# Fewer changes of TensorE's tile shape: scores beside value product, mask row and gate network on the full array

**Profile.** One profiled execution on the slowest core, in us unless ns is written; L12 is line 12 of the kernel. 1 busy time (PEld: TensorE's weight loads), 2 busy tenths in 40 slices (PEclk: granted clock), 3 DMA queues, 4 the chain that ended last, 5 costly groups with the idle time before them and its releaser, 6 DMA issues.

```text
span 815.7 us, 18272 instructions; the slowest of 8 cores (807.3 to 815.7 us)
## 1 busy us (share of the span) xinstructions
PE 739.7 (91%) x5769; PEld 610.3 (75%) x5769; DVE 533.4 (65%) x1404; ACT 363.9 (45%) x759; POOL 131.8 (16%) x216
## 2 busy tenths in 40 slices
PE   4998999989999899999999996988999999987675
PEld 2776899878887799997888874875677777766443
DVE  2897467698888476663434335745877777686674
ACT  2676333265656322224343433435666565653111
POOL 3210242200000122210000015620000000002330
PEclk9999899999999999999999998999999999996655
DMA  7930000000000110000000000000000000000000
GB/s 193 328 116 2 2 1 2 2 1 2 1 2 1 51 55 1 3 1 2 2 1 2 1 2 0 2 0 2 2 1 2 1 2 1 2 1 1 0 14 13
DMA packets 4228, 16.69 MB, mean 20 GB/s; under 512 B 540, under 2 KB 3165, under 8 KB 3370
## 3 DMA queue, kind: packets, MB, share of 16 engines
q1 hardware_dynamic: 3994, 15.46, 6.1%
q10 hardware_dynamic: 144, 0.08, 0.0%
HBM read 15.01 MB, written 0.52 MB: 19 GB/s over the span
## 4 chain that ended last, share of the span: by engine, by line
PE 79%; issue 7%; DVE 7%; ACT 4%; POOL 2%; DMA 0%; DVEq 0%; ACTq 0%; POOLq 0%
PE banks L1036 10%; PE banks L1048 7%; PE banks L292 6%; PE banks L214 4%; PE banks L232 4%; PE banks L714 4%; PE banks L757 3%; PE banks L218 3%; PE banks L270 3%; PE banks L221 3%; PE banks L319 2%; PE banks L315 2%; PE banks L734 2%; PE banks L1621 2%; PE banks L698 2%
## 5 line engine op out<-in xcount | busy, mean ns | idle before, releaser
L1036 PE MATMUL banks<-part_xn_t,w 128*128 128x128 f32 x768 | 103.7, 279 | 0.3 <-DVE part_h L1135 0.3
L64 POOL TENSOR_SCALAR rstd<-moments 128x1 f32<-128x1 f32 x72 | 14.3, 198 | 541.5 <-DVE moments L58 541.1
L1036 PEld LDWEIGHTS banks<-part_xn_t,w 128*128 128x128 f32 x768 | 95.1, 195 | 1.4 <-issue 1.4
L292 PE MATMUL banks<-constants,part_probs 128*77 128x128 f32 (+1 forms) x512 | 74.3, 283 | 2.1 <-DVE part_probs L509 1.9
L1048 PE MATMUL banks<-w,part_h 128*128 128x128 f32 x512 | 75.3, 280 | 0.1
L501 DVE TENSOR_REDUCE part_total<-part_probs 128x8 f32<-128x616 f32 (+1 forms) x64 | 57.2, 894 | 23.6 <-ACT part_probs L436 22.8
L292 PEld LDWEIGHTS banks<-constants,part_probs 128*77 128x77 f32 (+1 forms) x512 | 61.6, 152 | 12.7 <-issue 11.9
L1048 PEld LDWEIGHTS banks<-w,part_h 128*128 128x128 f32 x512 | 64.8, 192 | 2.0 <-issue 1.4
L436 ACT ACTIVATE part_probs<-part_probs 128x616 f32<-128x616 f32 (+1 forms) x64 | 51.2, 800 | 30.3 <-DVE part_probs L589 29.9
L927 POOL TENSOR_TENSOR r_ex<-constants,r_shifted 128x8 f32<-128x8 f32 (+1 forms) x24 | 50.0, 2081 | 80.8 <-DVE r_shifted L923 80.8
L1148 DVE SCALAR_TENSOR_TENSOR x_all<-banks,part_gates,x_all 128x128 f32<-128x128 f32 x128 | 44.4, 347 | 25.2 <-PE banks L1048 20.8
(11 more groups left out here) (224 smaller groups left out, 1519.2 us busy)
## 6 DMA issues: line engine op xcount, KB each, us to landing
w<-in_w SPq DMA_DIRECT2D x1, 3076.0 KB, 24.8
w<-in_w SPq DMA_DIRECT2D x1, 2064.0 KB, 13.6
w<-in_w SPq DMA_DIRECT2D x1, 2060.0 KB, 16.0
w<-in_w SPq DMA_DIRECT2D x1, 2049.5 KB, 30.4
w<-in_w SPq DMA_DIRECT2D x1, 2049.0 KB, 8.5
w<-in_w SPq DMA_DIRECT2D x1, 1160.0 KB, 32.3
x_all<-in_x SPq DMA_DIRECT2D x4, 128.0 KB, 8.6
out_x<-x_all SPq DMA_DIRECT2D x4, 128.0 KB, 1.8
```

What stands on the lines that cost most here:

```text
L292: last = nc.tensor.transpose(pt[part][0:height, j * 128:(j + 1) * 128], p[:, r, keys], k.ident)
L1036: last = nc.tensor.matmul(up[n % UPS][:, j * 128:(j + 1) * 128], w_in[:, col:col + 128], xn_t[b % 2][:, :], start=True, stop=True)
```

**Timings so far.**

| | before |
|---|---|
| time, median of 3 runs | 817.57 us (817.08 to 818.54) |
| span of the profiled execution | 815.7 us (slowest core; cores 807.3 to 815.7) |
| PE busy | 739.7 us, 91% |
| DVE busy | 533.4 us, 65% |
| ACT busy | 363.9 us, 45% |
| POOL busy | 131.8 us, 16% |
| chain that ended last | PE 79%, issue 7%, DVE 7%, ACT 4%, POOL 2% |

**Reference program.**

```python
# L0_ffn: gate network
g = jax.nn.gelu(xt @ wg1 + bg1, approximate=False)     # 128 -> 32
logits = g @ wg2                                       # 32 -> 8
probs = jax.nn.softmax(logits, axis=-1)
...
# L2_xattn: tanh attention, 16 heads of 64, one null key
q = jnp.tanh(q); k = jnp.tanh(k)
attn = jax.nn.softmax(jnp.einsum('bhid,bhjd->bhij', q, k) * scale, axis=-1)
out = jnp.einsum('bhij,bhjd->bhid', attn, v)
...
# L3_xattn: latent attention, 16 heads of 64, keys = 77 context rows + 128 own rows
sim = jnp.einsum('bhqd,bhfd->bhqf', q, k)
sim = sim - jax.lax.stop_gradient(jnp.max(sim, axis=-1, keepdims=True))
sim = jnp.where(kv_mask, sim, -jnp.inf)
out = jnp.einsum('bhqf,bhfd->bhqd', jax.nn.softmax(sim, axis=-1), v)
```

**Modification.** Three parts. In the latent attention (layer 3) the scores move behind slot 2, directly ahead of the value product, and the mask row's product takes all 128 rows (zeros below the first). In the tanh attention both halves of the scores are issued first, and then the work of slots 0 and 1. In the gate network the hidden product takes 128 columns (96 of zeros) and the logit product 128 rows. Zeroed tiles, their memsets, one small load and some counts go with it.

```diff
--- before.py
+++ after.py
@@ -257,11 +257,11 @@
         else:
             if layer == 3:
                 if n == 0:
-                    pe.wait_ge(k.row_ready, 2)
+                    pe.wait_ge(k.row_ready, 3)
                 for r in range(2):
 
                     slots = score[:, r, 0:SL * NK].rearrange("p (s n) -> p s n", n=NK)
-                    nc.tensor.matmul(slots[:, :, 0:C], k.ones16[0:1, :], k.mrow[0:1, b * C:(b + 1) * C].unsqueeze(1).to_broadcast([1, SL, C]),
+                    nc.tensor.matmul(slots[:, :, 0:C], k.ones16[:, :], k.mrow[:, b * C:(b + 1) * C].unsqueeze(1).to_broadcast([128, SL, C]),
                                      start=True, stop=False, skip_group_check=True)
             for c in range(SL):
                 ch = g * SL + c
@@ -353,9 +353,11 @@
         if i >= 2:
             turn_probs(pe, g, i, 1)
         in_slot(b, g, 1, project)
-        if layer != 1 and b < NB:
+        if layer == 0 and b < NB:
             scores(pe, b, g, i)
         in_slot(b, g, 2, project)
+        if layer == 3 and b < NB:
+            scores(pe, b, g, i)
         if i >= 2:
             value_product(pe, b, g, i)
         in_slot(b, g, 3, project)
@@ -771,10 +773,11 @@
         if n == G * NB + G:
             return project(NB - 1, OUT, before(NB + 1, OUT))
         behind = n > 0 and not (b == NB and g > 0)
-        for half in range(2):
-            if b < NB:
-                scores(pe, b, g, n, half)
-            in_slot(b, g, half, project)
+        if b < NB:
+            scores(pe, b, g, n, 0)
+            scores(pe, b, g, n, 1)
+        in_slot(b, g, 0, project)
+        in_slot(b, g, 1, project)
         for half in range(2):
             if behind:
                 value_product(pe, b, g, n, half)
@@ -980,13 +983,13 @@
     xn_t = [sb(f"xn_t{i}", [128, 128]) for i in range(2)]
     silu = [sb(f"silu{i}", [128, 256]) for i in range(2)] if layer == 1 else None
     h = [sb(f"h{i}", [128, 256 * PER]) for i in range(4)]
-    gate_h = sb("gate_h", [32, 128])
+    gate_h = sb("gate_h", [128, 128])
     gates = [sb(f"gates{i}", [128, E]) for i in range(2)]
     router = Router(k, E, 2, layer == 1, ((0, 0), (NB, 7 * NB))[layer])
     up = [k.psum[:, i, :] for i in range(UPS)]
     down = [k.psum[:, 3 + i, :] for i in range(2)]
 
-    xt, hidden, logits = k.psum[:, 5, 0:128], k.psum[0:32, 5, 128:256], k.psum[:, 5, 256:256 + E]
+    xt, hidden, logits = k.psum[:, 5, 0:128], k.psum[:, 5, 128:256], k.psum[:, 5, 256:256 + E]
     xt_full, xt_ready = sem("xt_full"), sem("xt_ready")
     up_full, h_ready, down_full, x_step = sem("up_full"), sem("h_ready"), sem("down_full"), sem("x_step")
     if layer == 0:
@@ -1013,7 +1016,7 @@
     def gate_hidden(pe, b):
         pe.wait_ge(xt_ready, b + 1)
         if layer == 0:
-            nc.tensor.matmul(hidden, w[:, 4096:4128], xn_t[b % 2][:, :], start=True, stop=True).then_inc(gate_h_full, 1)
+            nc.tensor.matmul(hidden, k.wg1[:, :], xn_t[b % 2][:, :], start=True, stop=True).then_inc(gate_h_full, 1)
 
     def route(pe, b):
         if layer == 0:
@@ -1501,6 +1504,7 @@
 
         k, nc, nb = self.k, self.k.nc, self.z.nb
         if n == 0:
+            nc.vector.memset(k.mrow[:, :], 0.0).then_inc(k.row_ready, 1)
             dve.wait_ge(k.ctx_rows_loaded, 16)
         if n < nb:
             nc.vector.bn_stats(self.stats[:, n, :], k.ctx_rows[:, n, :]).then_inc(self.stat_done, 1)
@@ -1516,15 +1520,16 @@
         if b == nb:
 
             dve.wait_ge(k.mask_loaded, 32)
-            nc.vector.tensor_scalar(k.mrow[:, :], k.mrow8[:, :], 0.0, NEG, ALU.is_equal, ALU.mult).then_inc(k.row_ready, 1)
             nc.vector.memset(k.ones16[:, :], 1.0).then_inc(k.row_ready, 1)
+            dve.wait_ge(k.row_ready, 1)
+            nc.vector.tensor_scalar(k.mrow[0:1, :], k.mrow8[:, :], 0.0, NEG, ALU.is_equal, ALU.mult).then_inc(k.row_ready, 1)
 
     def quantise(self, dve, i):
 
         k = self.k
         if i == 0:
             dve.wait_ge(k.loaded[7], k.loads[7])
-            dve.wait_ge(k.rows_filled, 2)
+            dve.wait_ge(k.rows_filled, 4)
         if 0 <= i <= Quantiser.OPS:
             last = self.weights.step(dve, i, k.w7_raw[:, :], k.w7_raw[:, :], 0)
             if i == Quantiser.OPS:
@@ -1829,12 +1834,12 @@
         k.kv6 = sb("kv6", [128, NB, C + 128])
         k.mask, k.mrow8 = sb("mask", [128, NB * C], U8), sb("mrow8", [1, NB * C], U8)
         k.mask_hi, k.mask_lo = sb("mask_hi", [128, NB, C]), sb("mask_lo", [128, NB, C])
-        k.mrow, k.ones16 = sb("mrow", [1, NB * C], BF16), sb("ones16", [1, 128], BF16)
+        k.mrow, k.ones16 = sb("mrow", [128, NB * C], BF16), sb("ones16", [128, 128], BF16)
         k.bias_rows = sb("bias_rows", [128, 3, 128])
         k.v4 = [sb(f"v4_{i}", [C + 1, HEADS, 65]) for i in range(2)]
         width = lambda n: a[n].shape[1]
         k.w0, k.w1, k.w2, k.w3, k.w4, k.w5 = (sb(f"w{p}", [128, width(f"w{p}")]) for p in range(6))
-        k.w1_gate = sb("w1_gate", [32, 9])
+        k.w1_gate, k.wg1 = sb("w1_gate", [128, 9]), sb("wg1", [128, 128])
         k.w7_raw, k.w7 = sb("w7_raw", [128, 768 + z.f]), sb("w7", [128, 2 * z.f + 384])
         k.f_parts = [(c, min(128, z.f - 128 * c)) for c in range((z.f + 127) // 128)]
         k.norm = Core()
@@ -1849,7 +1854,7 @@
         r.logits_full, r.peak_done, r.shifted_ready, r.ex_ready, r.linked, r.gates_ready = (
             sem("r_" + n) for n in ("logits_full", "peak_done", "shifted_ready", "ex_ready", "linked", "gates_ready"))
         k.loaded = [sem(f"w{p}_loaded") for p in range(8)]
-        k.loads = [16, 32, 16, 16, 16, 16, 16, 80]
+        k.loads = [16, 48, 16, 16, 16, 16, 16, 80]
         k.x_group = 2
         k.x_loaded = [sem(f"x{i}_loaded") for i in range(NB // k.x_group)]
         k.const_loaded, k.ctx_loaded, k.ctx_rows_loaded, k.rows_loaded = sem("const_loaded"), sem("ctx_loaded"), sem("ctx_rows_loaded"), sem("rows_loaded")
@@ -1904,7 +1909,9 @@
             for i in range(1, NB // k.x_group):
                 load_x(i)
             load(1, k.w1[:, :], a["w1"])
-            load(1, k.w1_gate[:, :], a["w1_gate"])
+            sp.wait_ge(k.rows_filled, 2)
+            load(1, k.w1_gate[0:32, :], a["w1_gate"])
+            load(1, k.wg1[:, 0:32], a["w1"][:, 4096:4128])
             sp.dma_start(k.ctx_rows[:, :, :], a["ctx_rows"].rearrange("c (b d) -> c b d", d=128)).then_inc(k.ctx_rows_loaded, 16)
             sp.dma_start(k.mask[:, :], a["mask"]).then_inc(k.mask_loaded, 16)
             sp.dma_start(k.mrow8[:, :], a["mask_row"]).then_inc(k.mask_loaded, 16)
@@ -1933,13 +1940,16 @@
         @block.gpsimd
         def _(pool):
             last_rows = z.f - z.f // 128 * 128
+            nc.gpsimd.memset(k.w1_gate[:, :], 0.0).then_inc(k.rows_filled, 1)
+            nc.gpsimd.memset(k.wg1[:, :], 0.0).then_inc(k.rows_filled, 1)
+            pool.wait_ge(k.rows_filled, 2)
             for i in range(2):
 
                 nc.gpsimd.memset(k.w7_raw[last_rows:128, 384 * i + 256:384 * i + 384], 1.0).then_inc(k.rows_filled, 1)
 
                 nc.gpsimd.memset(k.v4[i][:, :, :], 1.0).then_inc(k.ones_in, 1)
 
-            pool.wait_ge(k.rows_filled, 2)
+            pool.wait_ge(k.rows_filled, 4)
             pool.wait_ge(k.const_loaded, 16)
             emit(pool, "gpsimd")
```

**Effect.** The edit saved 0.96% of the run time.

The kernel takes 810.29 us (median of 4 runs, 808.13 to 810.86) against 817.33 us: a ratio of 0.9904, 95% interval 0.9887 to 0.9921. It is faster by 7.0 us. Runs in which the cores of a die took some per cent longer at a lower granted clock are left out, here and in the experiments.

A forecast was written before the change was run, and what follows sets the result against it. TensorE was taken to set the pace, with 79% of the chain of waits. Latent 5.6, tanh 3.2 plus 3.2 and gate 3.2 us made 15 us; two thirds, 10 us, off 817.33 us gave 807.5 us, range 802 to 815.

The forecast's parts named there:

- the price of a change: TensorE starts: each change between full 128x128 tile and smaller one costs 0.12 us (mask product) or 0.10 us (tanh scores).
- The gate network: Gate network: four changes fewer in each of eight batches, 3.2 us; moving columns stay, so nothing grows.
- The tanh attention: Tanh attention: two changes fewer in each of 16 steps, 3.2 us, plus perhaps 3.2 us of output projection wait.
- a wait of the output projection for ScalarE: Tanh attention: output projection, now after all scores of the step, may lose its 3.2 us wait for ScalarE.
- The latent attention: Latent attention: one change fewer in 32 steps (mask row), one more in 24 (scores), 56 in all, about 5.6 us.
- The strongest way to slower: Latent attention: scores end 0.87 us later in 24 steps; TensorE waits, 21 us lost, about 827 us; slower 0.06.
- the reason given: Latent attention: VectorE's 1.32 us gap before its sums gives room; exponentials wait for the last projection's copy anyway.
- The discount of a third: Whole kernel: of 15 us counted, two thirds taken, 10 us; VectorE and ScalarE, with little latent-attention slack, meet some.

**Why the prediction was right in direction and range, and where a step failed.**

The kernel became 7.0 us faster because TensorE, which sets the pace in three stages, changes less often between a full 128x128 tile and a smaller one. That is shown by putting changes back: with the gate network on 64 columns and 64 rows, as many changes as before and half of the padding, its stage went from 69.5 back to 72.5 us; with the mask row back on one row, a step of the latent attention went from 5.47 to 5.57 us, of 5.76 before; with the mask row on 64 rows, where the number of changes stays, nothing was lost (5.35 us). For the tanh attention it is shown by the steps alone: one that meets no new wait fell from 7.29 to 6.98 us with two changes less. The Trainium skill (TensorEngine Tiling (Array Packing), Key Properties) says that a change of the tiling mode drains TensorE; the 0.98 to 0.99 us ahead of a smaller product, instead of 0.89, agree. 807.5 us was forecast with a range of 802 to 815; it is 810.29. That it came so near is in part luck: the price of a change was taken too low, and waits that eat the gain were overlooked.

**The price of a change: too low.** It was read as 0.10 to 0.12 us, from the longer time up to the first product of the other shape. That is only its near side. The products behind the change are slowed too: with the gate network on half of the array, eight records behind the small product took 0.99 instead of 0.89 us, and the small product itself 0.37 instead of 0.23. One batch of that network, with four changes, takes 8.30 us before and 7.70 us after in a batch where nothing waits, 0.15 us a change. A step of the tanh attention that does not wait gives the same, 0.31 us for two. In the latent attention the scores' new place saves 0.19 us a step (5.76 to 5.57 with the mask row left as it was), where one change of 0.10 was counted.

**The gate network: 3.2 us forecast, 3.0 measured, two errors that offset each other.** Eight times 0.60 us would be 4.8 us. But batches take 7.9 us on average, not 7.70: the product that transposes the next batch comes earlier and, as the trace suggests, has to wait for VectorE's normalised rows. Most of such a wait is not listed as idle time, since the modelled ends of matmuls overlap it; from start to start the records ahead of that product, the product and those behind it took 0.2 to 0.5 us longer in four of five batches (core 0), the product alone up to 0.27 where it took 0.11. No run took this wait away.

**The tanh attention: the step that failed.** Forecast were 3.2 us for two changes less in each of 16 steps (15, as the last one had its scores in one piece already), and up to 3.2 us for a wait of the output projection for ScalarE, which coming after all scores of the step was to take away; the stage gave 1.3. The 3.2 us of that wait were taken for small ones in every batch, but it is one wait, 3.1 us on core 0, ahead of the last output projection of the stage, some 12 us after the last scores, where their order does not matter; after the change it is 3.3 us. And the new order puts the first value projection straight behind the output projection, into the same bank, so it waits until VectorE has copied that bank: 0.43 to 0.55 us in six batches, 2.7 us in all. A step without the output projection fell from 7.29 to 6.98 us, and the one with it rose from 7.29 to 7.61, so two steady steps take 14.59 us as before (14.58), and the gain of the stage lies in its first three steps alone (16.45 us before, 14.74 after). With that projection moved behind half of the value product the wait went away, two steps took 13.96 us, and the stage took 114.0 instead of 118.0 us at the full clock. The prediction counted what the move takes away, with nothing set against it, and did not look at which two users of a bank it brings together.

**The latent attention: 5.6 us forecast, 3.4 measured.** Per step the forecast was low: 32 times 0.10 for the mask row and 24 times 0.19 for the scores' new place beside the value product make 7.8 us, 0.97 a batch. In the five steady batches most of it arrives: together they took 120.0 us before (core 1) and 115.8 after (core 0), 0.83 us a batch less. With the mask row back on one row they took 117.0, so the scores' place gives 0.59 a batch (0.57 by the step) and the mask row 0.24 (0.40 by the step). What is missing went into the step without a projection, where a wait of the value product for ScalarE's copy grew from 0.29 to 0.40 us. And the start of the stage became longer: up to the third batch 55.1 us instead of 54.0 on these cores. There TensorE's longest wait grew from 1.40 to 1.90 us, and a stretch at the lower clock level followed, which core 1 before did not have. The forecast had taken TensorE's waits in this stage for almost nothing; those listed were 13.9 us before and 15.7 after. The end of the stage is no measure of the change: there the lower clock fell at other places from core to core, and stages of the changed kernel took from 206.7 to 212.6 us. How much of the lower clock in this stage (median of the cores 12.4 us before, 17.1 after) comes from the change stays open.

**The strongest way to slower** that was named, that scores which come later would cost TensorE 0.87 us in each of 24 steps, did not happen, for the reason given. VectorE had the slack: its idle time ahead of the sums fell from 23.6 to 18.2 us while its wait for the scores rose from 6.2 to 12.0. And in a steady step the exponentials start 0.41 us after ScalarE's copy of the last projection in both kernels (658.02 to 658.43 us before, 652.58 to 652.99 after). Only the first two batches of the stage show something of it, the 1.1 us above.

**The discount of a third** was too small: of 15 us counted 10 were forecast and 7 measured, so more than half was lost, and of a sum whose price was too low. The waits that were to eat it were expected at the softmax loop of the latent attention; the largest new one, 2.7 us, came up at a bank of the tanh attention.

**What to carry to other kernels.**

Where TensorE sets the pace, count the changes of tile shape a step, read the price on both sides of a change (here 0.10 us ahead and 0.10 behind around the gate network's hidden product), and pad small products with zeros to their neighbours' tile where that adds no moving columns (72.5 to 69.5 us for the gate network's stage; padding to 64 gained nothing). Before moving a product, check which products then follow each other in the same bank and who copies that bank out; the time between two users of a bank may have been hidden by what is being moved away. A group's wait is only worth what its count says: ask how many times it occurs before multiplying.

**What the runs showed of the hardware that was not expected.**

The price of a change lies on both sides of it: with the gate network on half of the array 0.98 instead of 0.89 us ahead of the hidden product, and 0.99 instead of 0.89 behind it. Two 64-row products in the two halves of the array run at once, also when they are short: with the mask row's product on 64 rows, one in each half, the two start 3 ns apart in the trace, and the scores follow 0.08 us after them, against 0.24 us on the full array.

The clock can fall after a pause. In the first steps of the latent attention TensorE waits for the softmax. Core 0 after and core 1 before, in stretches (us, busy time and count of PE, PEld, DVE, ACT, POOL, granted clock, DMA share, GB/s):

```profile
549.00:552.60 3.60, 1.43 (x9) 1.17 (x10) 2.94 (x4) 1.70 (x4) 0.00 (x0) 1.00 0.00 0
552.60:556.00 3.40, 3.40 (x17) 3.38 (x16) 2.92 (x6) 2.01 (x4) 0.74 (x2) 0.51 0.01 2
```

```profile
553.00:557.00 4.00, 1.82 (x12) 1.21 (x12) 2.38 (x4) 2.64 (x5) 0.28 (x1) 1.00 0.00 0
557.00:561.00 4.00, 3.94 (x30) 3.22 (x30) 3.48 (x6) 2.06 (x4) 0.74 (x2) 1.00 0.00 2
```

After, TensorE was busy for 1.43 of 3.60 us and the granted clock then stood at 0.51, the lower of its two levels (1.2 GHz), for 3.4 us, in which 17 records ran. Before, on core 1, TensorE was busy for 1.82 of 4.00 us, its longest wait was 1.40 us instead of 1.90, and the clock stayed up: 30 records in the next 4.0 us. All eight cores of the kernel after lose this stretch, four of the eight before. The pause alone does not decide: all eight cores before have the same wait of 1.40 us, and with the first value projection of the tanh attention moved, which leaves the latent attention and its wait of 1.90 us as they are, one core of eight kept the full clock. In the tail of the stage the cores of one run differ as well, by the same program: with 10.2 us at the lower level the latent attention took 206.7 us, with 17.1 us 210.6 to 210.8. But one core with 13.7 us took 210.9, so where the stretches fall counts beside how long they are.
